# Last two head pairs of a gated delta recurrence: one chain inside the last inverse, or two chains side by side behind it

### Which function is being tuned?

```python
def step(s, inp):                     # per head: s is 64 x 64
    qt, kt, vt, at, bt = inp
    s = s * at[..., None]
    u = jnp.einsum('bhd,bhdv->bhv', kt, s)
    s = s + bt[..., None, None] * (kt[..., None] * (vt - u)[..., None, :])
    out = jnp.einsum('bhdv,bhd->bhv', s, qt)
    return (s, out)
s_final, outs = jax.lax.scan(step, s0, (tm(q), tm(k), tm(v), tm(alpha), tm(beta)))
y = tm(outs)
y = y * jax.lax.rsqrt(jnp.mean(y * y, axis=-1, keepdims=True) + EPS) * head_norm_w
y = y.reshape(bsz, seq, H * DV)
y = x + y @ out_w * gate
...
```

### What does the change do?

The chain of the second-last pair is taken out of the last step. Both last chains now run behind it, block by block, first the instruction of pair `HP - 1`, then that of pair `HP`. The second has its own semaphores, its own SBUF tiles, and the PSUM banks `lv` that the level products used. The square and the norm of pair `HP - 1` move from GpSimd to ScalarE and VectorE; the two last projections add up in one PSUM bank, so `add_out` is not called for pair `HP - 1`. In the three `step` functions every `if b:` around a chain call becomes `if chained:`, and every chain helper takes its tiles from `lane(b)`.

```diff
-    def __init__(self, ctx, nc, name, per=1):
+    def __init__(self, ctx, nc, name, per=1, first=0):
         self.sem = ctx.enter_context(nc.semaphore(name))
-        self.per = per
+        self.per, self.first = per, first
 
     def at(self, hp, b, k=None):
 
         k = self.per if k is None else k
-        return hp * (B * self.per) + ((b + 1) * self.per + k)
+        return hp * (B * self.per) + ((b - self.first + 1) * self.per + k)
...
+LAST_CHAIN = dict(tensor=("x_mm", "u_mm", "o_mm", "su_mm"), scalar=("u_copy",), vector=("x_done", "s_done", "o_done"), gpsimd=())
+
+
 def delta_signals(nc, ctx):
 
-    return {engine: {name: Signal(ctx, nc, "b_" + name, per) for name, per in names.items()}
-            for engine, names in DELTA_SIGNALS.items()}
+    signals = {engine: {name: Signal(ctx, nc, "b_" + name, per) for name, per in names.items()}
+               for engine, names in DELTA_SIGNALS.items()}
+    for engine, names in LAST_CHAIN.items():
+        for name in names:
+            signals[engine]["last_" + name] = Signal(ctx, nc, "b_last_" + name, signals[engine][name].per, HP)
+    return signals
+
+class Lane:
+
+
+
+    def __init__(self, signals, read_banks, st, xsb, us, yt):
+        (self.x_mm, self.u_mm, self.o_mm, self.su_mm, self.u_copy, self.x_done, self.s_done, self.o_done) = signals
+        self.u_bank, self.s_bank = read_banks[:, :, 0:DK], read_banks[:, 0, DK:2 * DK]
+        self.x_bank = read_banks[:, :, 2 * DK:3 * DK]
+        self.read_banks, self.st, self.xsb, self.us, self.yt = read_banks, st, xsb, us, yt
+
+    def o_bank(self, c):
+        return self.read_banks[:, :, (2 + c) * DK:(3 + c) * DK]
...
-    st = sb("st", [P, DK]); xsb = sb("xsb", [P, 2, DK]); us = sb("us", [P, 2, DK])
-    yt = sb("yt", [P, NCF, 2, DK]); ysq = sb("ysq", [P, NCF, 2, DK]); yss = sb("yss", [P, NCF * 2])
-    ysd = sb("ysd", [P, NCF * 2]); yr = sb("yr", [P, NCF * 2]); yn = sb("yn", [P, NCF, 2 * DK])
-    yT = sb("yT", [P, TF]); qk = sb("qk", [P, T]); qkd = sb("qkd", [P, NCF, 2]); g1 = sb("g1", [P, T])
+    pair = lambda n, s: [sb(f"{n}{i}", s) for i in range(2)]
+    st = pair("st", [P, DK]); xsb = pair("xsb", [P, 2, DK]); us = pair("us", [P, 2, DK])
+    yt = pair("yt", [P, NCF, 2, DK]); ysq = pair("ysq", [P, NCF, 2, DK]); yss = pair("yss", [P, NCF * 2])
+    ysd = pair("ysd", [P, NCF * 2]); yr = pair("yr", [P, NCF * 2]); yn = pair("yn", [P, NCF, 2 * DK])
+    yT = pair("yT", [P, TF]); qk = sb("qk", [P, T]); qkd = sb("qkd", [P, NCF, 2]); g1 = sb("g1", [P, T])
...
-        u_bank, s_bank, x_bank = xo[:, :, 0:DK], xo[:, 0, DK:2 * DK], xo[:, :, 2 * DK:3 * DK]
-        o_bank = lambda c: xo[:, :, (2 + c) * DK:(3 + c) * DK]
...
+        turned_bank = lambda b: pa if b == HP else pb
+        out_bank = lambda b: wk[:, 1, :] if b >= HP - 1 else pb
...
+        loop_lane = Lane((x_mm, u_mm, o_mm, su_mm, u_copy, x_done, s_done, o_done), xo, st[0], xsb[0], us[0], yt[0])
+        last_lane = Lane((last_x_mm, last_u_mm, last_o_mm, last_su_mm, last_u_copy, last_x_done, last_s_done, last_o_done), lv,
+                         st[1], xsb[1], us[1], yt[1])
+
+        def lane(b):
+            return last_lane if b == HP else loop_lane
+
+        def own(b):
+            return 1 if b == HP else 0
...
             def chain_x(b, s):
 
-                p, (c, q) = (b - 1) % 3, divmod(s, 2)
-                pe.wait_ge(s_done.sem, s_done.at(0, b, s))
+                p, (c, q), ln = (b - 1) % 3, divmod(s, 2), lane(b)
+                pe.wait_ge(ln.s_done.sem, ln.s_done.at(0, b, s))
                 if s == 1:
                     pe.wait_ge(kq_up.sem, kq_up.at(0, b - 1))
                 if s > FIRST:
-                    pe.wait_ge(o_mm.sem, o_mm.at(0, b, s - FIRST))
+                    pe.wait_ge(ln.o_mm.sem, ln.o_mm.at(0, b, s - FIRST))
                 r, other, at = block_rows(q), block_rows(1 - q), s * C
                 for h in range(2):
-                    mm = nc.tensor.matmul(x_bank[r, h, :], kq[p][rows(h), at + q * Q:at + (q + 1) * Q], st[rows(h), :],
+                    mm = nc.tensor.matmul(ln.x_bank[r, h, :], kq[p][rows(h), at + q * Q:at + (q + 1) * Q], ln.st[rows(h), :],
                                           start=True, stop=True)
-                mm.then_inc(x_mm.sem, 1)
+                mm.then_inc(ln.x_mm.sem, 1)
...
             def chain_u(b, s):
-                p, (c, q) = b - 1, divmod(s, 2)
+                p, (c, q), ln = b - 1, divmod(s, 2), lane(b)
                 if s == 0:
                     pe.wait_ge(t_up.sem, t_up.at(0, b - 1))
                     pe.wait_ge(bv_done.sem, bv_done.at(0, b - 1))
-                    pe.wait_ge(o_done.sem, o_done.at(0, b - 1))
+                    if b < HP:
+                        pe.wait_ge(o_done.sem, o_done.at(0, b - 1))
+                    else:
+                        pe.wait_ge(lvl_done.sem, lvl_done.at(0, b - 1))
...
+                elif b == HP - 2:
+                    pe.wait_ge(acc_done.sem, acc_done.at(0, b - 1))
+                elif b == HP - 1:
+                    pe.wait_ge(acc_done.sem, acc_done.at(0, b - 1))
                 else:
-                    pe.wait_ge(acc_done.sem, acc_done.at(0, b - 1))
+                    pe.wait_ge(kh_copy.sem, kh_copy.at(0, HP - 1))
                 for c in range(NCF):
-                    mm = nc.tensor.transpose(pb[:, tile(c)], yn[:, c, :], ident[:, :])
+                    mm = nc.tensor.transpose(turned_bank(b)[:, tile(c)], yn[own(b)][:, c, :], ident[:, :])
                 mm.then_inc(yT_mm.sem, 1)
 
             def project(b):
                 pe.wait_ge(yT_copy.sem, yT_copy.at(0, b))
                 pe.wait_ge(scaled_wo, 1)
-                nc.tensor.matmul(pb[:, 0:TF], wo[:, b - 1, :], yT[:, :], start=True, stop=True).then_inc(out_mm.sem, 1)
+                nc.tensor.matmul(out_bank(b)[:, 0:TF], wo[:, b - 1, :], yT[own(b)][:, :], start=b < HP, stop=b != HP - 1).then_inc(out_mm.sem, 1)
...
-                more = b + 1 < HP
+                more, chained = b + 1 < HP, 0 < b < HP - 1
 
                 level(b, 0)
-                if b:
+                if chained:
                     chain_u(b, 0)
                 if more:
...
-            chain_u(HP, 0)
-            keep_busy(1, C)
-            chain_s(HP, 0)
-            keep_busy(2, C)
-            for s in range(1, NS):
-                chain_x(HP, s)
+            both = HP - 1, HP
+            for s in range(NS):
+                if s:
+                    for b in both:
+                        chain_x(b, s)
+                for b in both:
+                    chain_u(b, s)
                 keep_busy(1, C)
-                chain_u(HP, s)
-                keep_busy(1, C)
-                if s >= FIRST:
-                    chain_o(HP, s)
-                if s < NS - 1:
-                    chain_s(HP, s)
-                if s == 3:
-                    turn_y(HP - 1)
-                if s == 4:
-                    project(HP - 1)
-                if s < FIRST:
-                    keep_busy(2, C)
+                for b in both:
+                    if s >= FIRST:
+                        chain_o(b, s)
+                    if s < NS - 1:
+                        chain_s(b, s)
             keep_busy(5, T)
+            turn_y(HP - 1)
             turn_y(HP)
+            project(HP - 1)
             keep_busy(1, 2 * C)
             project(HP)
             keep_busy(4, T)
...
-            copy_u(HP, 0)
-            rms(HP - 1)
-            for s in range(1, NS):
-                copy_u(HP, s)
-                if s == 3:
-                    copy_yT(HP - 1)
-            act.wait_ge(o_done.sem, o_done.at(0, HP))
-            act.wait_ge(y_sum.sem, y_sum.at(0, HP - 1))
-            nc.scalar.activation(ysq[:], yt[:], ACT.Square).then_inc(y_sq.sem, 1)
-            rms(HP)
-            copy_yT(HP)
+            both = HP - 1, HP
+            for s in range(NS):
+                for b in both:
+                    copy_u(b, s)
+            for b in both:
+                ln = lane(b)
+                act.wait_ge(ln.o_done.sem, ln.o_done.at(0, b))
+                if b < HP:
+                    act.wait_ge(y_sum.sem, y_sum.at(0, b - 1))
+                nc.scalar.activation(ysq[own(b)][:], ln.yt[:], ACT.Square).then_inc(y_sq.sem, 1)
+            for b in both:
+                rms(b)
+            for b in both:
+                copy_yT(b)
...
-            take_s(HP, 0)
-            sum_y(HP - 1)
-            take_x(HP, 1)
-            take_s(HP, 1)
-            invert_y(HP - 1)
-            take_x(HP, 2)
-            take_s(HP, 2)
             so_far, gate, part = acc[:, 0, LEAD:], gateT[:, 0, LEAD:], ka[:, 0:TF]
-            for s in range(3, NS):
-                take_x(HP, s)
+            both = HP - 1, HP
+            for s in range(NS):
+                if s:
+                    for b in both:
+                        take_x(b, s)
                 if s < NS - 1:
-                    take_s(HP, s)
-                if s == 5:
```

(79 more changed lines are left out.)

120 lines of the change are left out of this document (63 added, 57 removed).

### What does the profiler show before the change?

The page is one execution under the profiler, slowest core; times in us unless marked ns, Lnnn a source line. Parts: engine busy times, 40 slices in busy tenths (PEclk is TensorE's granted clock), DMA queues, the critical chain, the costliest instruction groups (busy, mean ns, idle before and its releaser), DMA issues. The chain is left out here.

```text
span 463.0 us, 15126 instructions; the slowest of 8 cores (455.0 to 463.0 us)
## 1 busy us (share of the span) xinstructions
PE 401.4 (87%) x6463; PEld 301.2 (65%) x6463; DVE 310.7 (67%) x588; ACT 185.1 (40%) x410; POOL 161.5 (35%) x215
## 2 busy tenths in 40 slices
PE   2768988899889998998978999999879879979976
PEld 2346868688676786776868765574447754558764
DVE  3247786968868778697787522457977469956442
ACT  4424343342443433534322211232377752276632
POOL 1328494962934738447465200002300004200000
PEclk9979999999999999999989997999968998856876
DMA  6883000000000000000000000000000000000000
GB/s 168 226 252 96 4 3 4 2 4 4 3 4 3 4 4 2 4 3 3 6 1 4 4 2 0 0 1 0 0 1 1 2 0 0 1 0 0 1 0 17
DMA packets 8085, 9.68 MB, mean 21 GB/s; under 512 B 1066, under 2 KB 6612, under 8 KB 8020
## 3 DMA queue, kind: packets, MB, share of 16 engines
q1 hardware_dynamic: 8020, 8.73, 6.9%
HBM read 8.53 MB, written 0.20 MB: 19 GB/s over the span
## 5 line engine op out<-in xcount | busy, mean ns | idle before, releaser
L467 PE MATMUL b_wk<-b_td,b_em 64*64 64x64 f32 x1280 | 46.8, 221 | 3.1 <-DVE b_em L875 2.8
L721 ACT ACTIVATE b_ysb<-b_wk 128x512 f32<-128x512 f32 x40 | 23.9, 597 | 58.9 <-PE b_wk L467 58.9
L1849 POOL TENSOR_TENSOR d_qx<-d_qx,d_qc 128x1024 f32<-128x1024 f32 x6 | 14.1, 2350 | 91.9 <-DVE d_qx L1724 91.9
L467 PEld LDWEIGHTS b_wk<-b_td,b_em 64*64 64x64 f32 x1280 | 42.0, 136 | 5.3 <-DVE b_em L875 4.6
L1123 POOL TENSOR_TENSOR b_mt<-b_mt,b_em 128x192 f32<-128x192 f32 x48 | 39.1, 815 | 17.7 <-DVE b_em L875 17.7
L717 ACT ACTIVATE b_us<-b_xo 64x128 f32<-64x128 f32 x64 | 17.4, 272 | 65.2 <-PE b_xo L410 64.9
L452 PE MATMUL b_lv<-b_kq,b_kr 64*64 64x64 f32 x1536 | 37.2, 227 | 5.7 <-DVE b_kq L890 3.5
L484 PE MATMUL b_wk<-b_ysb,b_tT 64*64 64x64 f32 x1024 | 38.7, 223 | 0.1
L875 DVE TENSOR_TENSOR b_em<-b_lv,w_masks 128x512 f32<-128x512 f32 x48 | 32.7, 681 | 6.8 <-PE b_lv L452 6.3
L452 PEld LDWEIGHTS b_lv<-b_kq,b_kr 64*64 64x64 f32 x1536 | 30.6, 137 | 10.2 <-DVE b_kq L890 6.8
L1137 POOL TENSOR_TENSOR b_kr<-b_kr,b_tot 128x256 f32<-128x256 f32 x40 | 26.9, 673 | 27.3 <-PE b_lv L452 27.2
(11 more groups left out here) (241 smaller groups left out, 948.1 us busy)
## 6 DMA issues: line engine op xcount, KB each, us to landing
w_wqkv<-in_wqkv_dram SPq DMA_DIRECT2D x2, 768.0 KB
w_ff<-in_ff_w_dram SPq DMA_DIRECT2D x3, 256.0 KB, 5.1
w_w<-in_w_dram SPq DMA_DIRECT2D x2, 341.0 KB
w_wv<-in_v_w_dram SPq DMA_DIRECT2D x1, 512.0 KB, 6.7
w_wo<-in_out_w_dram SPq DMA_DIRECT2D x1, 512.0 KB, 11.3
w_awo<-in_wo_dram SPq DMA_DIRECT2D x2, 256.0 KB
w_wqka<-in_k_w_dram SPq DMA_DIRECT2D x1, 448.0 KB, 7.1
w_wqka<-in_q_w_dram SPq DMA_DIRECT2D x1, 448.0 KB, 8.3
```

Of the source, the lines that this page charges most:

```text
L467: mm = nc.tensor.matmul(wk[r, h, cols(c)], em[r, e_slot(l, h), cols(c)], td[b % 2][r, h, cols(c)], start=True, stop=True)
L721: nc.scalar.activation(ysb[:, :, :], wk[:, :, 0:TC], ACT.Copy).then_inc(y_copy.sem, 1)
```

### How fast was the old version?

| what | value |
|---|---|
| time before, median of 2 runs | 466.75 us (463.1 to 470.4) |
| profiled execution, its own time | 464.74 us |
| its span, slowest core (core 4) | 463.0 us |
| spans of all cores | 455.0 to 463.0 us |
| TensorE matmul busy in the span | 401.4 us, 87% |
| VectorE busy | 310.7 us, 67% |
| ScalarE, GpSimd busy | 185.1 us, 161.5 us |
| mean granted TensorE clock, median core of each die | 0.932 and 0.925 |

### Did it help?

Change in run time: +0.8%.

| what | before | after |
|---|---|---|
| time, median | 463.68 us (42 runs) | 470.11 us (43 runs) |
| ratio after to before | | 1.008 (95% interval 1.0061 to 1.0099) |
| profiled execution, its own time | 464.74 us | 466.12 us |
| span, slowest core | 463.0 us (core 4) | 464.3 us (core 6) |
| spans of all cores | 455.0 to 463.0 us | 462.0 to 464.3 us |

The change made the kernel 0.8% slower, about 3.7 us.

What follows compares the result with a forecast made beforehand. Chains of short instructions across TensorE, ScalarE and VectorE were taken to set the pace of 55 us of serial work. Terms -3.6 + 1.1 + 1.2 = -1.3 us, from about 465 to 467 us, gave 464 us, range 460 to 468.5 us.

Steps and rivals of the forecast that it cites:

- The last step gets shorter, by 3.6 us from 25.3 us: Last step's inverse: without chain and preparation it takes 21.7 us, from the first step's 23.2 us, a gain of 3.6 us.
- The 1.5 us granted for the preparation of the next pair: Last step: estimated preparation time on the first step's path, subtracted from its 23.2 us because the last step has none.
- One block of the two chains costs 2.47 + 0.15 us: Tail: one block of the lone chain takes 2.47 us; the second chain fits into VectorE's waits, adding only 0.15 us.
- A second chain adds 0.15 us a block: Tail: its matmuls queue ahead of the first chain's, half a VectorE instruction, 1.2 us over eight blocks.
- The end costs 1.2 us more: Behind the chains: second projection, 0.91 us, and its filler are exposed, 1.2 us together; the doubled norm hides behind filler matmuls.
- a fixed 6.27 us: Behind the chains: length of the filler matmuls expected to hide the doubled norm on VectorE and ScalarE.
- The time ends on the other side if the chains do not hide each other, 469 us: Tail: second chain's instructions lengthen every block, so the time is about 469 us; no chance of its own given.
- gaps in the emptier last step would work the same way: Last step: gaps lower the granted clock and so could also make the kernel slower; no separate size or chance given.
- the 6.4 us of this case: Tail: growth if the chains do not hide each other, about 0.8 us times 8 blocks, instead of 1.1 us.
- The sum, -3.6 + 1.1 + 1.2 = -1.3 us: Whole change: last step's gain of 3.6 us, chains' cost of 1.1 us and end's cost of 1.2 us, net -1.3 us.

### Why was the prediction wrong?

The main cause of the slowdown is TensorE's clock in the tail. The changed kernel runs its two last chains at half clock, 27.3 to 30.7 us of it on every core, where the kernel before lost 6.8 us on four cores and 20.5 us on four. It came with the filler that the rewrite of the tail dropped: with that filler put back the half clock was gone on all eight cores and the delta stage (all that stands ahead of the attention stage) ended at 288.0 to 290.2 us instead of 297.6 to 300.0 us; with the filler thinned in the kernel before, that kernel spent 23.9 to 27.3 us at half clock too. Counted from the first `take_level` of the last step to the last addition into `acc`, the work that was changed took 55.4 to 56.6 us on four cores and 60.9 to 61.3 us on four before, 62.8 to 64.4 us after the change, and 55.1 to 55.9 us after it with the filler put back. The executions without a profile agree: of 352 core spans of the changed kernel none is under 460.8 us, and with the filler put back 8 of 32 were under 457 us. Point by point:

- **The last step gets shorter, by 3.6 us from 25.3 us.** The mechanism was right and the size too high. The inverse went from 25.3 to 23.2 us (medians of the cores 25.7 and 23.2 us). The 1.5 us granted for the preparation of the next pair, which the first step carries and the last does not, did not show: the first step took 23.2 us with it and the last takes 23.2 us without it. The last step has 3.4 us at half clock of its own; on the one core with 6.8 us the inverse took 23.9 us instead of 23.2 to 23.3 us. From these figures I estimate that 3.4 us of half clock there cost some 0.7 us, which is too little to have hidden the 1.5 us.
- **One block of the two chains costs 2.47 + 0.15 us.** This is the step that failed. The 2.47 us was the block of one core at full clock, applied to all eight blocks and all cores. The blocks took 4.1 to 4.5 us at half clock, and the chains 29.4 us (median) instead of the 22.1 us that the prediction amounts to on core 4, from which it was read (21.0 + 1.1 us). The kernel before showed the risk in its own trace: its core 2 had blocks of 3.76 to 4.91 us. The price was read from the slowest core alone, and that one was slowest for another reason, its attention stage (172.4 us, against 164.5 to 164.7 us on six of the others).
- **A second chain adds 0.15 us a block.** Too small as well, but not the main cause. At full clock, with the same filler, two chains take 3.00 us and one takes 2.47 us: 0.53 us more. At half clock, with the same thin filler, it is 4.14 us against 3.50 us in the same block: 0.64 us more. The chains do hide each other for the most part; run one after the other they would take two whole blocks.
- **The end costs 1.2 us more, for a second projection and its filler, and the doubled norm hides behind the filler matmuls.** Right. From the transpose to the last addition the end took 3.17 us on every core before and 4.25 us on every core after the change, 1.08 us more. The `keep_busy(5, T)` ahead of the transpose was taken as a fixed 6.27 us, which it is not: it was partly at half clock there, it took 7.21 us on core 6 after the change, and 4.56 us at full clock. It is what the transpose waits for in both kernels: the normalized output was ready at 284.25 us and turned at 287.39 us before (core 4), ready at 291.93 us and turned at 295.74 us after (core 6). With the clock held the wait was 0.97 to 0.98 us, and the whole end took 8.8 us, less than the 9.4 us of before. TensorE and VectorE, core 6 after the change and behind the "..." core 4 before:

```profile
288.69 7.21 PE L612 MATMUL b_wk<-hT,ident 128*128 128x512 f32 x10
291.37 0.56 DVE L1135 TENSOR_TENSOR b_yn<-b_yt,b_yr 128x384 f32<-128x384 f32 x1
295.74 0.49 PE L601 MATMUL b_pb<-ident,b_yn 128*128 128x128 f32 x3
...
283.69 0.56 DVE L1089 TENSOR_TENSOR b_yn<-b_yt,b_yr 128x384 f32<-128x384 f32 x1
287.39 0.49 PE L561 MATMUL b_pb<-ident,b_yn 128*128 128x128 f32 x3
```

- **The time ends on the other side if the chains do not hide each other, 469 us; gaps in the emptier last step would work the same way.** The chains did get 5.9 us longer (medians 23.5 and 29.4 us), near the 6.4 us of this case, but not for its reason: with the clock held a second chain adds 0.53 us a block. The clock was named, but at the wrong place and with no price. Filling the last step left the tail at half clock for 27.3 to 30.7 us, so no run shows that the emptied last step had a part in it.
- **The sum, -3.6 + 1.1 + 1.2 = -1.3 us, so a slightly faster kernel.** What was missing was the clock's term. With the filler put back, so that the clock held, the stage ended on core 4 at 289.4 us against 290.6 us before, close to the sum, but that is luck: there the last step began 0.8 us earlier, the inverse gained 2.0 us instead of 3.6 us, the chains cost 2.1 us instead of 1.1 us, and the end gained 0.4 us instead of costing 1.2 us. The median core gained 3.0 us (292.5 to 289.5 us) and the latest one 5.9 us (296.1 to 290.2 us), more than the sum, since the kernel before had half clock in its own tail. As changed, the delta stage ends at 300.0 us at the latest, where it ended at 296.1 us before, 3.9 us later, and the measured 0.8% are 3.7 us; the median core lost 5.7 us. The two profiled executions differ by less, 464.74 and 466.12 us, since the slowest core of the one before had 8 us more in its attention stage.

By the Trainium skill, page "TensorE: Matmul & The Clock Gate", section "Part 1: The HAM clock gate (the "warmup" mystery)", the array runs at 1.2 GHz when idle and at 2.4 GHz when it has been busy. The trace has those two levels. But TensorE was not idle in the plain sense when the clock fell: it was busy for 2.23 of the 2.70 us before, and its waits there were 0.21 and 0.26 us long. In the 14 us before the fall no core's TensorE paused for longer than 0.69 us. Read as "only a long pause costs the clock", the rule would not have given this fall, and the measurement decides: here the clock fell with nothing but short waits before it. The waits are these, TensorE on core 6 after the change:

```profile
261.35 0.33 PE L420 MATMUL b_xo<-b_st,b_kq 64*64 64x64 f32 x4 [0.21 <-DVE b_st L895]
...
262.07 0.44 PE L445 MATMUL b_xo<-b_xsb,b_tT 64*64 64x64 f32 x4 [0.26 <-DVE b_xsb L909]
...
263.81 0.37 PE L420 MATMUL b_xo<-b_st,b_kq 64*64 64x64 f32 x2 [0.21 <-DVE b_st L898]
```

What stays open: how little filler would still hold the clock. From the third block on, between one filler a block (2.81 us at full clock, but not held) and two (3.00 us, held) nothing was tried. Nor was a shorter `keep_busy(5, T)`. What the changed kernel with the full filler gains in time is not settled either: 467.69 us (4 runs) against 470.44 us (2 runs) for the kernel before on the same chip is no measured interval, and the changed kernel was not run beside them.

### What carries over to other kernels?

Where a tail of short dependent instructions sets the end, its filler matmuls are part of the design: when work is moved into that tail, keep them, and count what each block costs at both clocks (here 3.0 and 4.1 to 4.5 us for two chains, 2.5 to 2.9 and 3.8 to 4.9 us for one). A time that does not move is no proof that a change did nothing, where the slowest of eight cores sets it: thinning the filler of the kernel before made four cores some 5 us slower and left the time at 470.50 us against 470.44 us. Before pricing a stretch, read the granted clock and the block length on all cores, since the slowest core of one execution need not be the slowest one in the part that changes.

### What did the runs show of the hardware?

- The half clock, once it came, stayed for 20.5 us or more in every kernel whose tail had thin filler, and filler added behind the fall did not end it sooner (30.7 to 34.1 us). On all eight cores, before the change and after it, it ended within the unbroken `keep_busy(5, T)`, on core 6 after the change within its 7.21 us: the clock over 290 to 298 us was 0.75.
- VectorE's state update takes 0.28 us and ScalarE's copy 0.27 us at either clock; four 64x64 matmuls together take 0.44 us at full clock and 0.69 us at half. With that a block of two chains went from 3.00 to between 4.1 and 4.5 us, with one filler less in it.
- A third level of the granted clock appears in the attention stage, on core 1 of the kernel with all the filler back, and in that profile the stage took 171.5 to 175.1 us on the four cores that had it for 60 us or more, instead of 164.5 to 164.9 us:

```profile
360.00:380.00 20.00, 16.89 (x115) 14.43 (x116) 10.24 (x19) 12.72 (x28) 0.00 (x0) 1.00 0.00 1
...
395.00:405.00 10.00, 10.00 (x39) 5.53 (x38) 9.90 (x14) 2.71 (x5) 2.36 (x2) 0.81 0.01 2
```

The Trainium skill, in the same section of "TensorE: Matmul & The Clock Gate", tells of a peak-current limit that takes a die to 13/16 of the clock, 0.81, when enough of its cores run dense matmuls. The level agrees; that it is this limit no run here shows, and its extent differs: in the profile of before cores 4 and 5 were at 0.81 for 61.8 and 65.1 us, and cores 6 and 7 of the same die not at all. In every profile that has it, it comes to a pair of neighbouring cores together.
